# Eight chained graph layers per pair of graphs: the loop written out, and the incidence product as one 258-column matmul per graph

## The chip, the cores and the metric

One core of one Trainium2 chip runs the whole program. The metric is device time in microseconds of one execution, from the first to the last instruction of the program with what lies around them; the median of several executions counts.

## What is computed

There are 128 graphs of 128 nodes with 256 features; the weights are shared. Cut to what matters, one graph goes through four layers, each followed by a residual sum and a LayerNorm:

```python
H   = (adj != 0)                      # incidence, 128 x 128
w   = adj[0]                          # weight of each hyperedge
Dn  = 1 / (H @ w);  Be = 1 / H.sum(axis=0)     # node and edge degrees, 0 where the sum is 0
G   = diag(Dn) @ H @ diag(Be) @ H.T            # used twice by layer 1
x = LN(x + (G @ LN(relu(G @ x @ W1.T + b1)) @ W2.T + b2 + x))
x = LN(x + relu(concat(x, adj @ x / rowsum(adj)) @ W.T))
x = LN(x + gcn3(x, adj))              # three products adj @ (x @ W) + b, relu between
x = LN(x + relu(adj @ x @ K) * mask)
```

The change touches how `G` is made. Products are done in float32: an operand is split into a rounded part (`_hi`) and the rest (`_lo`), and three products of the parts (float32r) stand for one float32 product.

## The kernel before, in words

Graphs are worked on in 64 pairs. Every engine has its own instruction stream, written by hand, and semaphores say when one engine may go on. The work of one pair is cut into stages, and a step `n` runs stages of six pairs at once: `LAG` gives how many steps behind its pair a stage runs (`G`, `Tr`, `Gx` of pair n; `R`, `P`, `GP` of pair n-1; `xT`, `XAB`, `AXB` of pair n-2; and so on up to `F`, the last norm, of pair n-5; `prep` prepares the incidence of pair n+1). `steps` (line 184) runs `fill` for the first three steps, `body` for steps 3 to 7, a hardware loop of 13 rounds with four steps in each (8 to 59), and `body` again for steps 60 to 68.

The stages that the text below speaks of, in the order in which each engine issues them in a step:

- **TensorE (PE)**: `R` (product with W1), `G` (line 307: four matmuls of 130 columns, two halves of `BH` for each graph, into one PSUM bank), `xT` (transpose of x1; waits for `n1.done`), `H2W`, `Ax2`, `XAB`, `H1`, `AP3` (line 467; writes PSUM bank 7, which `G` uses too, so it waits for `gd_made`), `P`, `Tr`, `AXB`, `H1W`, `Ax3`, `Gx`, `GP` (line 377; waits for `p_made`), `H2`, `TK`.
- **VectorE (DVE)**: `make_x1` (line 850), the splits `x1T_lo`, `h2w_lo`, `ax_lo` (line 817), then the degrees of pair n mixed with `prep` of pair n+1 (lines 879 to 928: `dn_max`, `HT`, `dn_inv`, `ht_count`, `dinv`, the rounded weight column of `BH`, `be`, `Gd`, and the split of the reciprocal `be_parts`), then the third norm's sum `n_s` (line 1133, after `AP3`), its statistics, `n_shift` (line 847), then `h_var` and `h_veps` of the wide norm (lines 945 and 948), `p_f` (line 964, signals `p_made`), `agg`, more splits and statistics.
- **ScalarE (ACT)**: applies norms (`x`, line 586), relu of `R` (`r_f`), rounds `x1T_hi`, `r_hi`, `h2w_hi`, `r_hi`, `ax_hi` (line 567), `sq`, copies of the adjacency, `xbw_hi` and `xa`, then relu and rounding of `H1` (`h_f` line 591, `h_hi`), the root of norm 3, its application, the root of norm 4, `h_mean` (line 649).
- **GpSimd (POOL)**: the masked `n_s` (line 1274), `r_lo` twice (line 1213), `sq` twice (lines 1219 and 1221), `A_lo`, `n_s` (line 1282), `h_lo` (line 1205), `BH` twice (line 1233, `make_BH`), `x2c` (line 1293), `xb` (line 1243), and later a second `h_lo`.

`h_veps` is an operation on 128x2 elements whose two inputs and output lie in SBUF.

Of the kernel before, what the change touches and what calls it, by code (L numbers as in the profile page):

```python
# [25 lines left out]
            H2W=6, H1W=6, G=7, AP3=7, Ax3=7)  # L26
BANKS = 8
FILL = 3
UNROLL = 4
FIRST_IN_LOOP = 8  # L30


def build(nc, x, adjT, w1T, w2T, wab, v1, v2, v3, wk, columns, rows, eye, out):
# [3 lines left out]
    assert (C, GP_, D, DH) == (128, 2, 256, 512) and NP % UNROLL == 0 and NP > FIRST_IN_LOOP  # L37
    END = NP + LAG["F"]

    with ExitStack() as ctx:  # L40
# [32 lines left out]
        be_r, be_parts = sb("be_r", [2], F32R), sb("be_parts", [2, 2])  # L73

        BH = sb("BH", [2, 2, C + 2], F32R)
        dn_max, dn_inv, dinv = sb("dn_max", [2]), sb("dn_inv", [2]), sb("dinv", [2])
        Gd = sb("Gd", [2, C])
# [60 lines left out]
        dn_1, dn_2, dn_3, gd_made = sem("dn_1"), sem("dn_2"), sem("dn_3"), sem("gd_made")  # L138
# [19 lines left out]
        def begun(pair):  # L158

            return not isinstance(pair, int) or pair >= 0  # L160

        def upto(pair):

            return min(pair, NP - 1) + 1 if isinstance(pair, int) else pair + 1

        def first(n, j):

            return isinstance(n, int) and n == j

        def active(stage, n):  # L170
            return not isinstance(n, int) or 0 <= n - LAG[stage] < NP

        def bank(stage, pair):

            filling = isinstance(pair, int)
            if filling and stage == "Tr" and pair in (1, 2):
                return 3
            if filling and stage == "GP" and pair == 0:
                return 2
            if filling and stage == "xT" and pair == 0:  # L180
                return 6
            return BANK[stage]

        def steps(eng, fill, body):

            stop = NP - UNROLL
            fill()
            for n in range(FILL, FIRST_IN_LOOP):
                body(n, n)
# [23 lines left out]
        def _(sp):  # L213
# [33 lines left out]
            def body(n, k):  # L247
                if not isinstance(n, int) or n + 2 < NP:
                    input_free(n - 2)
                    if isinstance(n, int):  # L250
                        load(n + 2)
                    else:
                        sp.dma_start(at_in[:, (k + 2) % RING],
                                     adjT[bass.ds(n + 2, 1)].rearrange("a p g c -> p (a g) c")
                                     ).then_inc(at_loaded[(k + 2) % RING], 16)
                        sp.dma_start(x_in[:, (k + 2) % RING],
                                     x[bass.ds(n + 2, 1)].rearrange("a p g c -> p (a g) c")
                                     ).then_inc(x_loaded[(k + 2) % RING], 16)
                if active("F", n):
                    p = n - LAG["F"]  # L260
                    sp.wait_ge(n4.done, upto(p))
                    src = x4[(k - LAG["F"]) % 2]
                    if isinstance(p, int):
                        sp.dma_start(out[p], src[:]).then_inc(stored[(k - 5) % 2], 16)
                    else:
                        sp.dma_start(out[bass.ds(p, 1)].rearrange("a p g c -> p (a g) c"),
                                     src[:]).then_inc(stored[(k - 5) % 2], 16)

            steps(sp, fill, body)
# [5 lines left out]
        def _(pe):  # L275
# [82 lines left out]
            def P(n, k):  # L358
# [39 lines left out]
            def XAB(n, k):  # L398
# [162 lines left out]
            steps(pe, fill, body)  # L561
# [3 lines left out]
        def _(act):  # L565
# [99 lines left out]

            def split_w1(h):
# [4 lines left out]
            def fill():  # L671
                act.wait_ge(consts_step, 1)
                act.activation(h_std[:, 0:1], eps_c[:], ACT.Sqrt).then_inc(table_loaded, 1)
                act.wait_ge(table_loaded, 1)
                act.wait_ge(columns_loaded, 16)
# [3 lines left out]
                split_w1(1)  # L679

# [7 lines left out]
                copy_A(1, 1)  # L688
                act.wait_ge(wab_loaded, 16 * KD)
# [20 lines left out]
                out_XAB(2, 2)  # L710
                for dst, src in ((v_s[2], v_f[2]), (wk_s, wk_f)):
# [4 lines left out]
            def body(n, k):  # L716
# [94 lines left out]
            steps(act, fill, body)  # L811
# [3 lines left out]
        def _(dve):  # L815
# [60 lines left out]
            g_dn = psum[:, BANK["G"], 0:2 * (C + 2)].rearrange("p (g c) -> p g c", g=2)  # L876
            dn = g_dn[:, :, C]
# [9 lines left out]
            def degree_inverse(n, k):  # L887
                dve.wait_ge(dn_2, upto(n))
                dve.scalar_tensor_tensor(out=dinv[:], in0=dn, scalar=0.0, in1=dn_inv[:],
                                         op0=ALU.is_gt, op1=ALU.mult).then_inc(dn_3, 1)  # L890

            def make_Gd(n, k):
# [3 lines left out]
                dve.tensor_tensor(Gd[:], g_dn[:, :, 0:C], bc(dinv[:], [C, 2, C], 2), ALU.mult).then_inc(gd_made, 1)  # L896
# [18 lines left out]
            def edge_inverse(n, k):  # L915
                q = n + 1
                w = at_in[:, (k + 1) % RING, :, 0:1]
# [3 lines left out]
                dve.reciprocal(be_parts[:, 1, :], be[:]).then_inc(be_made, 1)  # L921
                dve.wait_ge(w_hi, upto(q))
                dve.tensor_tensor(BH[:, 1, :, C:C + 1], w, f(BH[:, 0, :, C:C + 1]), ALU.subtract).then_inc(w_lo, 1)
                dve.wait_ge(be_made, upto(q))
                dve.tensor_copy(be_r[:], be_parts[:, 1, :]).then_inc(be_hi, 1)
                dve.wait_ge(be_hi, upto(q))
                dve.tensor_copy(be_parts[:, 0, :], f(be_r[:]))
                dve.tensor_tensor(be_parts[:, 1, :], be_parts[:, 1, :], f(be_r[:]), ALU.subtract).then_inc(be_lo, 1)
# [82 lines left out]
            def fill():  # L1011
# [75 lines left out]
            def body(n, k):  # L1087
# [32 lines left out]
                if active("prep", n):  # L1120
                    w_high_edge_max(n, k)
# [77 lines left out]
            steps(dve, fill, body)  # L1199
# [3 lines left out]
        def _(pool):  # L1203
# [97 lines left out]
            steps(pool, fill, body)  # L1301
# [42 lines left out]
```

## Time and profile before

| | |
|---|---|
| median of 3 runs | 1470.65 us (1470.1 to 1474.69) |
| time of the profiled execution | 1472.7 us |
| its span, first to last instruction | 1470.8 us |
| granted TensorE clock, mean | 0.99 |
| busy: PE, PEld, DVE, ACT, POOL | 97%, 92%, 78%, 71%, 60% |

PE is the matmul engine and PEld its weight loads, which overlap the matmuls; busy time is a share of the span. Matmul records are longer than the distance between two matmuls, since they are pipelined: what a matmul costs in a row of them is read from start to start. A step is one pass through all the stages, so a step's length times 64 is nearly the whole time.

### The profile page before, as it was taken

The numbers are of one execution on the slowest core, as the hardware profiler recorded it, in microseconds if no ns is written. First come the engines' busy times: TensorE is split into PE (matmuls) and PEld (weight loads), VectorE is DVE, ScalarE is ACT, GpSimd is POOL, SyncE is SP. The second block draws the span as 40 slices with busy tenths as digits, with TensorE's granted clock in tenths as the row PEclk, the third lists the DMA queues.
The fourth block names the chain that finished last, engine by engine and source line by source line (L and its number), as shares of the span: only waits on it lengthen the run. The fifth ranks groups of instructions, "written<-read, shape, count | busy, mean of one in ns | idle before, by whom it ended". The sixth has DMA issues, their size and how long they took to land. (4 is left out here: it accounts for less than half of the span.)

```text
span 1470.8 us, 34536 instructions
## 1 busy us (share of the span) xinstructions
PE 1420.3 (97%) x10896; PEld 1355.6 (92%) x10896; DVE 1151.5 (78%) x4066; ACT 1051.4 (71%) x2378; POOL 889.0 (60%) x840
## 2 busy tenths in 40 slices
PE   6899999999999999999999999999999999999974
PEld 6799999999999999999999999999999999999973
DVE  6678878878878888788788788788787887887663
ACT  3577777777777777777777777777777767777853
POOL 4565675675575576566566566566566566567532
PEclk9999999999999999999999999999999999999997
DMA  4001101101101101101101101100100110110000
GB/s 135 23 12 37 37 20 37 36 18 36 36 18 36 36 18 36 36 18 36 36 18 36 36 19 34 36 25 29 36 28 25 36 30 23 36 36 9 16 15 22
DMA packets 29819, 45.45 MB, mean 31 GB/s; under 512 B 3408, under 2 KB 12240, under 8 KB 29776
## 3 DMA queue, kind: packets, MB, share of 16 engines
q1 hardware_dynamic: 29776, 44.91, 9.7%
q8 instruction: 22, 0.36, 0.1%
q14 instruction: 21, 0.17, 0.0%
HBM read 28.12 MB, written 16.78 MB: 31 GB/s over the span
## 5 line engine op out<-in xcount | busy, mean ns | idle before, releaser
L1205 POOL TENSOR_TENSOR h_lo<-h_f,h_hi 128x512 fp32r<-128x512 f32 x128 | 165.2, 1291 | 339.9 <-ACT h_hi L567 339.9
L586 ACT ACTIVATE x<-n_s,n_shift,n_rstd 128x256 f32<-128x256 f32 x384 | 208.6, 591 | 65.9 <-DVE n_shift L847 63.1
L825 DVE BATCH_NORM_STATS2 n_st<-n_s 128x6 f32<-128x256 f32 x512 | 188.1, 409 | 7.6 <-POOL n_s L1282 5.2
L581 ACT ACTIVATE n_std<-n_mv,eps_c 128x2 f32<-128x2 f32 x256 | 74.8, 292 | 158.9 <-DVE n_mv L830 158.8
L1213 POOL TENSOR_TENSOR r_lo<-r_f,r_hi 128x512 fp32r<-128x512 f32 x128 | 164.0, 1304 | 38.2 <-ACT r_hi L567 38.1
L1274 POOL TENSOR_TENSOR n_s<-tk,mask 128x512 f32<-128x512 f32 x64 | 66.7, 1042 | 168.4 <-issue 82.6
L279 PE MATMUL psum<-v_hi,h_hi 128*128 128x256 f32 x512 | 149.4, 292 | 4.9 <-issue 4.9
L591 ACT ACTIVATE h_f<-psum,columns 128x256 f32<-128x256 f32 x256 | 107.6, 472 | 54.2 <-PE psum L279 54.2
L279 PE MATMUL psum<-w2c_hi,r_hi 128*128 128x258 f32 x512 | 145.0, 283 | 0.9 <-POOL r_lo L1213 0.9
L279 PE MATMUL psum<-v_lo,h_hi 128*128 128x256 f32 x512 | 145.3, 284 | 0.0
L279 PE MATMUL psum<-w2c_hi,r_lo 128*128 128x258 f32 x512 | 144.8, 283 | 0.0
L279 PE MATMUL psum<-v_hi,h_lo 128*128 128x256 f32 x512 | 144.8, 283 | 0.0
L279 PE MATMUL psum<-w2c_lo,r_hi 128*128 128x258 f32 x512 | 144.8, 283 | 0.0
L279 PE MATMUL psum<-gx_hi,w1T_hi 128*128 128x256 f32 x512 | 143.9, 281 | 0.0
L279 PE MATMUL psum<-A_f,x 128*128 128x128 f32 x1024 | 137.7, 278 | 5.9 <-ACT x L586 4.8
L279 PE MATMUL psum<-gx_lo,w1T_hi 128*128 128x256 f32 x512 | 143.3, 280 | 0.0
L279 PE MATMUL psum<-gx_hi,w1T_lo 128*128 128x256 f32 x512 | 143.3, 280 | 0.0
L279 PEld LDWEIGHTS psum<-A_f,x 128*128 128x128 f32 x1024 | 127.3, 194 | 6.5 <-ACT x L586 5.2
L817 DVE TENSOR_TENSOR ax_lo<-psum,ax_hi 128x512 fp32r<-128x512 f32 x128 | 87.8, 686 | 27.1 <-ACT ax_hi L567 27.1
L279 PE MATMUL psum<-wab_hi,x1T_hi 128*128 128x512 f32 x256 | 107.4, 419 | 0.0
L279 PEld LDWEIGHTS psum<-v_hi,h_hi 128*128 128x128 f32 x512 | 97.8, 191 | 5.5 <-issue 5.5
L591 ACT ACTIVATE r_f<-psum,columns 128x256 f32<-128x256 f32 x256 | 99.1, 463 | 4.1 <-PE psum L279 4.1
(146 smaller groups left out, 5113.5 us busy)
## 6 DMA issues: line engine op xcount, KB each, us to landing
x_in<-x_in_dram SPq DMA_DIRECT2D x64, 256.0 KB, 2.7
out<-x SPq DMA_DIRECT2D x64, 256.0 KB, 2.0
at_in<-adjT SPq DMA_DIRECT2D x64, 128.0 KB, 2.1
x<-v_in SPq DMA_DIRECT2D x3, 256.0 KB, 5.9
n_s<-w2T_in SPq DMA_DIRECT2D x2, 256.0 KB, 3.2
r_f<-w1T_in SPq DMA_DIRECT2D x2, 256.0 KB, 4.7
h_f<-wab_in SPq DMA_DIRECT2D x2, 256.0 KB, 5.9
rows<-rows_in SPq DMA_DIRECT2D x1, 256.0 KB, 5.9
```

Source lines behind the costliest of these rows:

```text
L279: return pe.matmul(o, a, b, start=start, stop=stop)
L581: act.activation(nm.std[:], nm.mv[:, :, 1], ACT.Sqrt, bias=eps_c[:, 0:1]).then_inc(nm.rooted, 1)
L586: last = act.activation(dst[:, g, :], nm.s[:, g, :], ACT.Identity, scale=nm.rstd[:, g:g + 1], bias=nm.shift[:, g:g + 1])
L591: return act.activation(dst[:, m].rearrange("p g c -> p (g c)"), psum[:, BANK[stage] + extra, (m % 2) * 2 * C:(m % 2 + 1) * 2 * C], ACT.Re ...
L817: return dve.tensor_tensor(dst[1][:], src, f(dst[0][:]), ALU.subtract).then_inc(signal, 1)
L825: last = dve.bn_stats(nm.st[:, g, :], nm.s[:, g, :])
L1205: return pool.tensor_tensor(dst[1][:], src, f(dst[0][:]), ALU.subtract).then_inc(signal, 1)
L1213: pool.tensor_tensor(r_s[1][:, half], r_f[:, half], f(r_s[0][:, half]), ALU.subtract).then_inc(r_lo[h], 1)
L1274: pool.tensor_tensor(n4.s[:], tk[:], bc(mask[:], [C, 2, D], 2), ALU.mult).then_inc(tk_masked, 1)
```

## The change

1. **Straight line.** The loop in `steps` is gone; all steps from 3 to 68 are written out for each engine, and counts that came from registers are constants.
2. **One incidence matmul per graph.** `BH` holds, for each graph, `[H*Be_hi | H*Be_rest | w_hi | w_lo]`, 258 columns. PE multiplies it by `HT` once and leaves the four parts unsummed, the two graphs in banks 5 and 7 (6 and 7 for pair 2). Bank 5 belongs to `P` otherwise, so `G` waits for `p_made` of pair n-2 and `P` for `gd_made` of pair n.
3. **Sums on VectorE.** `dn` is the sum of the last two columns (a new `tensor_reduce`), `dn_max` and `dinv` read it from SBUF, and `Gd` comes from one operation that scales the low half (`Gl`) and two that add the scaled high half.
4. **Rounding moves.** The rounded weight column and the rounded reciprocal `be_r` are made by ScalarE (`round_edges`, between `xa` and the relu of `H1`), the rests `w_lo` and `be_rest` by GpSimd in `make_BH`.

```diff
-            with eng.Fori(FIRST_IN_LOOP, stop - UNROLL + 1, UNROLL) as base:
-                for k in range(UNROLL):
-                    body(base + k, k)
...
+            for n in range(FILL, END):
                 body(n, n)
...
             def G(n, k):
...
+                if begun(p - 2) and not first(n, 2):
+                    pe.wait_ge(p_made, upto(p - 2))
                 if begun(p - 5):
                     pe.wait_ge(ax3_lo, upto(p - 5))
                 for g in range(2):
-                    o = psum[:, BANK["G"], g * (C + 2):(g + 1) * (C + 2)]
-                    mm(o, HT[:, g, :], BH[:, 0, g, :], True, False)
-                    last = mm(o, HT[:, g, :], BH[:, 1, g, :], False, True)
+                    last = mm(psum[:, bank("G", p)[g], 0:2 * C + 2], HT[:, g, :], BH[:, g, :], True, True)
...
             def P(n, k):
...
+                if not first(n, 2):
+                    pe.wait_ge(gd_made, upto(n))
...
+            def round_edges(n, k):
+                q = n + 1
+                act.wait_ge(at_loaded[(k + 1) % RING], at_count(q, k + 1))
+                if begun(n):
+                    act.wait_ge(pe_did["G"], upto(n))
+                copy(BH[:, :, 2 * C:2 * C + 1], at_in[:, (k + 1) % RING, :, 0:1]).then_inc(w_hi, 1)
+                act.wait_ge(be_made, upto(q))
+                if begun(q - 1):
+                    act.wait_ge(bh_made, upto(q - 1))
+                copy(be_r[:], be_inv[:]).then_inc(be_hi, 1)
...
             def degree_max(n, k):
                 dve.wait_ge(pe_did["G"], upto(n))
-                dve.tensor_scalar(dn_max[:], dn, TINY, None, ALU.max).then_inc(dn_1, 1)
+                dve.tensor_reduce(dn[:], out_G(n, 2 * C, 2 * C + 2), AX_X, ALU.add).then_inc(dn_0, 1)
+                dve.wait_ge(dn_0, upto(n))
+                dve.tensor_scalar(dn_max[:], dn[:], TINY, None, ALU.max).then_inc(dn_1, 1)
...
-                dve.scalar_tensor_tensor(out=dinv[:], in0=dn, scalar=0.0, in1=dn_inv[:],
+                dve.scalar_tensor_tensor(out=dinv[:], in0=dn[:], scalar=0.0, in1=dn_inv[:],
...
-                dve.tensor_tensor(Gd[:], g_dn[:, :, 0:C], bc(dinv[:], [C, 2, C], 2), ALU.mult).then_inc(gd_made, 1)
+                dve.tensor_tensor(Gl[:], out_G(n, C, 2 * C), bc(dinv[:], [C, 2, C], 2), ALU.mult).then_inc(gl_made, 1)
+                dve.wait_ge(gl_made, upto(n))
+                for g in range(2):
+                    last = dve.scalar_tensor_tensor(out=Gd[:, g, :], in0=psum[:, bank("G", n)[g], 0:C],
+                                                    scalar=dinv[:, g:g + 1], in1=Gl[:, g, :],
+                                                    op0=ALU.mult, op1=ALU.add)
+                last.then_inc(gd_made, 1)
...
             def make_BH(n, k):
                 q = n + 1
-                pool.wait_ge(be_lo, upto(q))
+                pool.wait_ge(w_hi, upto(q))
+                pool.tensor_tensor(BH[:, :, 2 * C + 1:2 * C + 2], at_in[:, (k + 1) % RING, :, 0:1],
+                                   f(BH[:, :, 2 * C:2 * C + 1]), ALU.subtract).then_inc(w_lo, 1)
+                pool.wait_ge(be_hi, upto(q))
+                pool.tensor_tensor(be_rest[:], be_inv[:], f(be_r[:]), ALU.subtract).then_inc(be_lo, 1)
                 if begun(n):
                     pool.wait_ge(pe_did["G"], upto(n))
-                for h in range(2):
-                    last = pool.tensor_tensor(BH[:, h, :, 0:C], f(HT[:]), bc(be_parts[:, h, :], [C, 2, C], 2),
-                                              ALU.mult)
-                last.then_inc(bh_made, 1)
+                pool.tensor_tensor(BH[:, :, 0:C], f(HT[:]), bc(f(be_r[:]), [C, 2, C], 2), ALU.mult)
+                pool.wait_ge(be_lo, upto(q))
+                pool.tensor_tensor(BH[:, :, C:2 * C], f(HT[:]), bc(be_rest[:], [C, 2, C], 2),
+                                   ALU.mult).then_inc(bh_made, 1)
```

Three places show what moves. On VectorE, between `ax_lo` and the third norm's sum `n_s`, a step had these rows:

```order
L817 TENSOR_TENSOR ax_lo<-psum,ax_hi 128x512
L881 TENSOR_SCALAR dn_max<-psum 128x2
L903 TENSOR_SCALAR HT<-at_in 128x256
L885 RECIPROCAL dn_inv<-dn_max 128x2
L907 TENSOR_REDUCE ht_count<-HT 128x2
L889 SCALAR_TENSOR_TENSOR dinv<-psum,dn_inv 128x2
L911 CAST BH<-at_in 128x2
L913 TENSOR_SCALAR be<-ht_count 128x2
L896 TENSOR_TENSOR Gd<-psum,dinv 128x256
L921 RECIPROCAL be_parts<-be 128x2
L923 TENSOR_TENSOR BH<-at_in,BH 128x2
L925 CAST be_r<-be_parts 128x2
```

(`COPY be_parts<-be_r` and one more subtraction follow ahead of `n_s`.) Now it has these:

```order
L811 TENSOR_TENSOR ax_lo<-psum,ax_hi 128x512
L876 TENSOR_REDUCE dn<-psum 128x2
L878 TENSOR_SCALAR dn_max<-dn 128x2
L906 TENSOR_SCALAR HT<-at_in 128x256
L882 RECIPROCAL dn_inv<-dn_max 128x2
L910 TENSOR_REDUCE ht_count<-HT 128x2
L886 SCALAR_TENSOR_TENSOR dinv<-dn,dn_inv 128x2
L915 TENSOR_SCALAR be<-ht_count 128x2
L893 TENSOR_TENSOR Gl<-psum,dinv 128x256
L896 SCALAR_TENSOR_TENSOR Gd<-psum,dinv,Gl 128x128 x2
L922 RECIPROCAL be_inv<-be 128x2
L1126 TENSOR_TENSOR n_s<-psum,x2c 128x512
```

Five operations left, `dn` and two halves of `Gd` came, and `dn_max` and `dinv` no longer read PSUM.

On ScalarE, between `xa` and the root of the third norm, the two small copies are new:

```order
L546 ACTIVATE xa<-psum 128x512
L546 ACTIVATE BH<-at_in 128x2
L546 ACTIVATE be_r<-be_inv 128x2
L570 ACTIVATE h_f<-psum,columns 128x256 x2
L546 ACTIVATE h_hi<-h_f 128x512
L560 ACTIVATE n_std<-n_mv,eps_c 128x2
```

`h_f` and `h_hi` now stand behind `be_r`, which waits for VectorE's `be_inv`.

On GpSimd, between `n_s` and `xb` of a step, two operations on 128x2 elements are new ahead of the two large `BH`:

```order
L1279 TENSOR_TENSOR n_s<-n_s,x 128x512
L1198 TENSOR_TENSOR h_lo<-h_f,h_hi 128x512
L1223 TENSOR_TENSOR BH<-at_in,BH 128x2
L1226 TENSOR_TENSOR be_rest<-be_inv,be_r 128x2
L1229 TENSOR_TENSOR BH<-HT,be_r 128x2x128
L1231 TENSOR_TENSOR BH<-HT,be_rest 128x2x128
L1290 TENSOR_TENSOR x2c<-x,rows 128x512
L1240 TENSOR_TENSOR xb<-x_in,b2half 128x512
```

`x2c` and `xb` follow them in the same queue.

## Rows read from the trace of the kernel before

**Rows 1.** The page's first part: busy time, share and count of each engine.
```profile
PE 1420.3 (97%) x10896; PEld 1355.6 (92%) x10896; DVE 1151.5 (78%) x4066; ACT 1051.4 (71%) x2378; POOL 889.0 (60%) x840
```
**Rows 2.** Waits, 176 to 1330 us: us in total, times, longest.
```profile
PEld psum L279 <- DVE p_f L964: 10.6, 52, 0.3
ACT x L586 <- issue: 2.9, 12, 0.3
```
**Rows 3.** Timeline of POOL, one step: start us, us, line, operation [idle before <-releaser].
```profile
691.49 2.55 POOL L1213 TENSOR_TENSOR r_lo<-r_f,r_hi 128x512 fp32r<-128x512 f32 x2 [0.67 <-ACT r_hi L567]
694.01 1.33 POOL L1219 TENSOR_TENSOR sq<-sq 128x512 f32<-128x512 f32 x1
...
696.11 0.74 POOL L1205 TENSOR_TENSOR A_lo<-at_in,A_hi 128x256 fp32r<-128x256 f32 x1
...
698.07 1.31 POOL L1205 TENSOR_TENSOR h_lo<-h_f,h_hi 128x512 fp32r<-128x512 f32 x1
699.32 1.21 POOL L1233 TENSOR_TENSOR BH<-HT,be_parts 128x256 fp32r<-128x256 f32 x2
...
701.70 1.30 POOL L1243 TENSOR_TENSOR xb<-x_in,b2half 128x512 f32<-128x512 f32 x1
...
713.32 1.29 POOL L1213 TENSOR_TENSOR r_lo<-r_f,r_hi 128x512 fp32r<-128x512 f32 x1 [0.42 <-ACT r_hi L567]
```
**Rows 4.** Timeline of DVE, the same step.
```profile
694.57 0.15 DVE L889 SCALAR_TENSOR_TENSOR dinv<-psum,dn_inv 128x2 f32<-128x2 f32 x1
694.63 0.73 DVE L911 CAST BH<-at_in 128x2 fp32r<-128x2 f32 x1
...
695.35 0.41 DVE L896 TENSOR_TENSOR Gd<-psum,dinv 128x256 f32<-128x256 f32 x1
...
696.89 0.69 DVE L1133 TENSOR_TENSOR n_s<-psum,x2c 128x512 f32<-128x512 f32 x1
...
700.09 0.45 DVE L847 SCALAR_TENSOR_TENSOR n_shift<-n_mv,n_rstd 128x2 f32<-128x2 f32 x1
...
702.21 0.81 DVE L948 SCALAR_TENSOR_TENSOR h_veps<-h_var,eps_c 128x2 f32<-128x2 f32 x1
...
703.49 0.88 DVE L964 SCALAR_TENSOR_TENSOR p_f<-psum,h_rstd,betaW 128x256 f32<-128x256 f32 x2
...
710.11 0.73 DVE L857 TENSOR_SCALAR x<-n_s,n_mv,n_rstd 128x256 f32<-128x256 f32 x2
```
**Rows 5.** Timelines of POOL and of DVE in step 63, which has no `make_BH`.
```profile
1379.54 1.30 POOL L1243 TENSOR_TENSOR xb<-x_in,b2half 128x512 f32<-128x512 f32 x1
...
1381.30 0.16 DVE L948 SCALAR_TENSOR_TENSOR h_veps<-h_var,eps_c 128x2 f32<-128x2 f32 x1
```
**Rows 6.** Timeline of POOL over the end of a loop round: `r_lo` of two steps.
```profile
230.67 2.56 POOL L1213 TENSOR_TENSOR r_lo<-r_f,r_hi 128x512 fp32r<-128x512 f32 x2 [0.42 <-ACT r_hi L567]
...
252.93 2.55 POOL L1213 TENSOR_TENSOR r_lo<-r_f,r_hi 128x512 fp32r<-128x512 f32 x2 [0.65 <-ACT r_hi L567]
```
**Rows 7.** Timeline of PE: stages `G`, `xT`, `AP3` and the start of `P`.
```profile
710.51 0.56 PE L279 MATMUL psum<-BH,HT 128*128 128x130 f32 x4
710.91 0.65 PE L394 MATMUL psum<-ident,x 128*128 128x128 f32 x4
...
717.95 0.28 PE L279 MATMUL psum<-h2w_hi,A_hi 128*128 128x256 f32 x1
...
718.66 0.28 PE L279 MATMUL psum<-w2c_hi,r_hi 128*128 128x258 f32 x1
718.78 0.28 PE L279 MATMUL psum<-w2c_lo,r_hi 128*128 128x258 f32 x1
```
**Rows 8.** Timeline of ACT: relu and rounding of `H1`, and a small operation.
```profile
696.15 0.84 ACT L591 ACTIVATE h_f<-psum,columns 128x256 f32<-128x256 f32 x2 [0.34 <-PE psum L279]
697.03 0.63 ACT L567 ACTIVATE h_hi<-h_f 128x512 fp32r<-128x512 f32 x1
...
701.84 0.15 ACT L649 ACTIVATE h_mean<-psum 128x2 f32<-128x2 f32 x1
```

More of the change, by code:

```diff
@@ L25 @@
 BANK = dict(R=0, Ax2=0, Tr=0, GP=0, H1=1, Gx=1, XAB=2, AXB=2, TK=2, H2=3, xT=4, P=4,
-            H2W=6, H1W=6, G=7, AP3=7, Ax3=7)
+            H2W=6, H1W=6, G=(5, 7), AP3=7, Ax3=7)
 BANKS = 8
 FILL = 3
-UNROLL = 4
-FIRST_IN_LOOP = 8
 def build(nc, x, adjT, w1T, w2T, wab, v1, v2, v3, wk, columns, rows, eye, out):
@@ L36, in build @@
     KD, KH = D // C, DH // C
-    assert (C, GP_, D, DH) == (128, 2, 256, 512) and NP % UNROLL == 0 and NP > FIRST_IN_LOOP
+    assert (C, GP_, D, DH) == (128, 2, 256, 512) and NP % 2 == 0 and NP > 8
     END = NP + LAG["F"]
@@ L72, in build @@
         ht_count, be = sb("ht_count", [2]), sb("be", [2])
[L73 to L77, printed above, removed]
+        be_inv, be_r, be_rest = sb("be_inv", [2]), sb("be_r", [2], F32R), sb("be_rest", [2])
+        BH = sb("BH", [2, 2 * C + 2], F32R)
+        dn, dn_max, dn_inv, dinv = sb("dn", [2]), sb("dn_max", [2]), sb("dn_inv", [2]), sb("dinv", [2])
+        Gl, Gd = sb("Gl", [2, C]), sb("Gd", [2, C])
         GT = [sb(f"GT{b}", [2, C]) for b in range(2)]
@@ L137, in build @@
             sem(s) for s in ("ht_made", "ht_counted", "be_max", "be_made", "be_hi", "be_lo", "bh_made"))
-        dn_1, dn_2, dn_3, gd_made = sem("dn_1"), sem("dn_2"), sem("dn_3"), sem("gd_made")
+        dn_0, dn_1, dn_2, dn_3, gl_made, gd_made = (sem(s) for s in ("dn_0", "dn_1", "dn_2", "dn_3", "gl_made", "gd_made"))
         w_hi, w_lo, gt_made, gx_hi, gx_lo = (sem(s) for s in ("w_hi", "w_lo", "gt_made", "gx_hi", "gx_lo"))
@@ L158, in begun, with steps @@
         def begun(pair):
-            return not isinstance(pair, int) or pair >= 0
+            return pair >= 0
         def upto(pair):
-            return min(pair, NP - 1) + 1 if isinstance(pair, int) else pair + 1
+            return min(pair, NP - 1) + 1
         def first(n, j):
-            return isinstance(n, int) and n == j
+            return n == j
         def active(stage, n):
-            return not isinstance(n, int) or 0 <= n - LAG[stage] < NP
+            return 0 <= n - LAG[stage] < NP
         def bank(stage, pair):
-            filling = isinstance(pair, int)
-            if filling and stage == "Tr" and pair in (1, 2):
-                return 3
[L178 to L181, printed above, removed]
+            if stage == "G" and pair == 2:
+                return 6, 7
+            if stage == "Tr" and pair in (1, 2):
+                return 3 * pair
+            if stage == "GP" and pair == 0:
+                return 2
+            if stage == "xT" and pair == 0:
+                return 3
             return BANK[stage]
-        def steps(eng, fill, body):
-            stop = NP - UNROLL
+        def steps(fill, body):
             fill()
-            for n in range(FILL, FIRST_IN_LOOP):
-                body(n, n)
-            with eng.Fori(FIRST_IN_LOOP, stop - UNROLL + 1, UNROLL) as base:
-                for k in range(UNROLL):
-                    body(base + k, k)
-            for n in range(stop, END):
+            for n in range(FILL, END):
                 body(n, n)
         def at_count(p, k):
-            if isinstance(p, int):
-                return 16 * (p // RING + 1)
-            return (p + (RING - k % RING)) * (16 // RING)
+            return 16 * (p // RING + 1)
         def f(ap):
@@ L247, in body @@
             def body(n, k):
-                if not isinstance(n, int) or n + 2 < NP:
+                if n + 2 < NP:
                     input_free(n - 2)
[L250 to L258, printed above, removed]
+                    load(n + 2)
                 if active("F", n):
@@ L261, in body @@
                     sp.wait_ge(n4.done, upto(p))
[L262 to L269, printed above, removed]
+                    sp.dma_start(out[p], x4[p % 2][:]).then_inc(stored[p % 2], 16)
+            steps(fill, body)
             for j in range(2):
@@ L389, in xT @@
                 pe.wait_ge(n1.done, upto(p))
-                if not first(n, 2):
+                if first(n, 2):
+                    pe.wait_ge(betaW_made, 1)
+                else:
                     pe.wait_ge(p_made, upto(p))
@@ L559, in body @@
                     TK(n, k)
-            steps(pe, fill, body)
+            steps(fill, body)
         @block.scalar
@@ L674, in fill @@
                 act.wait_ge(table_loaded, 1)
+                round_edges(-1, -1)
                 act.wait_ge(columns_loaded, 16)
@@ L679, in fill @@
                 split_w1(1)
+                round_edges(0, 0)
                 relu_r(1, 1, 0)
@@ L688, in fill @@
                 copy_A(1, 1)
+                round_edges(1, 1)
                 act.wait_ge(wab_loaded, 16 * KD)
@@ L742, in body @@
                     out_XAB(n, k)
+                if active("prep", n):
+                    round_edges(n, k)
                 if active("H1", n):
@@ L782, in body @@
                     p = n - 5
-                    if not isinstance(p, int):
-                        act.wait_ge(stored[(k - 5) % 2], (p - (k - 5) % 2) * 8)
-                    elif p >= 2:
+                    if p >= 2:
                         act.wait_ge(stored[p % 2], 16 * (p // 2))
@@ L809, in body @@
                     root(n1, n - 1)
-            steps(act, fill, body)
+            steps(fill, body)
         @block.vector
@@ L920, in edge_inverse @@
                     dve.wait_ge(bh_made, upto(q - 1))
[L921 to L928, printed above, removed]
+                dve.reciprocal(be_inv[:], be[:]).then_inc(be_made, 1)
             def prep(n, k):
@@ L1197, in body @@
                     shift(n2, n - 2)
-            steps(dve, fill, body)
+            steps(fill, body)
         @block.gpsimd
@@ L1299, in body @@
                     lo(h2_s, h2_f[:], h2_lo)
-            steps(pool, fill, body)
+            steps(fill, body)
 def kernel(x, adj, L0_gnn_W1, L0_gnn_b1, L0_gnn_gamma, L0_gnn_beta, L0_gnn_W2, L0_gnn_b2, L1_gnn_W,
```

18 lines of the change are left out of this document (7 added, 11 removed).

## The prediction

> **What bounds the kernel now.** The page's first part comes first [rows 1]: PE is busy for 97% of the span, so it looks as if matmuls set the time. The waits of the steady part contradict it [rows 2]: in 52 steps of 52, PE's weight load waits for `p_f`, 10.6 us in all, 0.20 us a step. A unit that waits every step for something of its own step is following, not leading. What leads is found by going back from `p_f` in the timelines. Step time, from one `r_lo` to the next, is 713.32 - 691.49 = 21.83 us [rows 3]. From `r_lo` on POOL works without a gap up to the end of `xb` at 703.00, which is 11.51 us. On DVE `h_veps`, 2 elements per partition, starts at 702.21 and takes 0.81 us [rows 4]: it ends at 703.02, 0.02 us behind `xb`. No semaphore joins the two. In step 63, where POOL has no `BH` to make, `xb` is over at 1380.84, `h_veps` starts at 1381.30 and takes 0.16 us [rows 5]. So a DVE operation with two operands in SBUF waits for the POOL operation that is running. `n_shift` shows the same (it ends at 700.54, the second `BH` at 700.53) and so does the `CAST` of 2 elements, which ends at 695.36 with POOL's first `sq` at 695.34; `dinv`, which reads PSUM, takes 0.15 us in the middle of that `sq` [rows 3, 4].
>
> This closes a ring: POOL 11.51 us from `r_lo` to `xb`, then `h_veps`, then 10.30 us (703.02 to 713.32) of DVE and ACT in a row, through `p_f`, statistics and ACT's roundings, to the next `r_lo`. The two legs make up the step, and PE has no part in them. What lengthens POOL's leg lengthens the step; what shortens PE does not.
>
> **The change part by part.** Durations are those of the profiled execution, 1472.7 us, which is 2.05 us over the median of the runs; the sum is made on it and moved down by 2.05.
>
> *Loop.* A step that contains the end of a round takes 252.93 - 230.67 = 22.26 us [rows 6], 0.43 us more than another. There are 13 rounds, so 12 ends: -5.2 us. ACT shows part of it, 0.24 us of waiting for nothing visible 12 times [rows 2]. Steps 4 to 7 and 60 to 68 are straight code already and have no longer steps, so I put nothing against it.
>
> *PE.* `G` goes from 0.40 us (710.51 to 710.91) to two matmuls at 0.12 us each, as those of 258 columns are spaced [rows 7]: 0.16 us saved a step, 10.2 us in 64. I cost it at nothing: behind `G` stands `xT`, and its operand `x` is finished at 710.84, just ahead of `xT`'s start at 710.91 [rows 4, 7]. PE then waits there for DVE. The new waits of `G` and `P` are for things that earlier stages of PE waited for already.
>
> *DVE.* Five small operations go. But `CAST` only stood waiting for POOL's `sq`, and in its place stand `dinv`, now with two SBUF operands, and `be`; they can't be done before 695.36 either. Then `Gl`, 0.41 us as `Gd` has now, and two operations of 128 columns: two of 256 in `p_f` take 0.88 us, so an estimate of 0.6. `Gd` is ready at about 696.5 and not at 695.76 [rows 4], 0.7 us later; `be_inv` follows at 696.6. What is late: `AP3`, which started at 695.95 (717.95 a step later [rows 7]) and waits for `Gd`; so `n_s` goes from 696.89 to about 697.65 and `n_shift` from 700.09 to about 700.85. That delay is covered as long as `h_veps` still comes before the end of `xb`.
>
> *ACT.* The copy to `be_r` waits for `be_inv`, takes some 0.15 us as `h_mean` does, and the relu of `H1` stands behind it: `h_f` starts at 696.75, not 696.15, and `h_hi` ends at 698.26, not 697.66 [rows 8]. POOL would take `h_lo` at 698.07 [rows 3]; it now starts at about 698.33. On the ring: +0.26 us.
>
> *POOL.* Two operations on 2 elements come into the leg. From 256 elements (0.74 us) and 512 (1.31 us) the line goes down to 0.17 us at 2 [rows 3]; starts overlap a little, so 0.15 us each, +0.30. The ends are 0.05 us each, an issue alone, and 0.74, the nearest row as it stands; I stay near the line, since both its rows lie on the same kind of operation.
>
> Sum: 0.26 + 0.30 = 0.56 us for each of the 59 steps, 4 to 62, that make `BH`: +33.0 us. Does `h_veps` still meet `xb`? The second `BH` now ends at 701.09, `n_shift` at 700.85 waits for it, so all behind moves by 0.55 us as `xb` does, and `h_veps` finds it running. 1472.7 - 5.2 + 33.0 = 1500.5, and less 2.05: **1498 us**. Within this case the POOL operations at 0.05 us and no late `h_lo` would give 1471, and each at 0.25 us 1510.
>
> **The rivals.**
>
> *PE is the bound after all* (not slower). Then 64 x 0.16 and the loop go off: 1470.65 - 10.2 - 5.2 = 1455. For it: 97% [rows 1]. The Trainium skill (Perfetto Trace Analysis, Identifying the Most-Contended Engine) warns of matmul busy time and would look at the share of weight loads instead, which is 92% here; by that rule too PE is the one to shorten, and the same 1455 comes out. Against it: the wait for `p_f` in every step, and the ring that closes without PE. It decides if the two new POOL operations find room, and the ring has none.
>
> *The loop alone* (not slower). If POOL's additions vanish, or the ring has another 0.5 us that I don't see, only the ends of the rounds go: 1470.65 - 5.2 = 1465.5, 0.35% below.
>
> *`h_veps` gets in ahead of `xb`* (faster). If `n_shift` came before the second `BH`, at 700.45, `h_veps` would find `x2c` ending and pass; the leg loses `xb`, and PE's slack of 0.20 + 0.16 us a step is what can be gained: 59 x 0.36 = 21 us, so 1444. Against it: `n_shift` comes at 700.85 and would have to come 0.4 us sooner.
>
> *`n_shift` misses the second `BH`* (slower still). If it comes after 701.09, or POOL is 0.25 us less late than I think, it waits for `x2c`, to 702.0 or 702.3; `h_veps` then comes 1.67 us later, free, and ends 0.9 to 1.1 us later than now: 1519 to 1532. The distance is 0.24 us.
>
> *`HT` loses its turn.* `dn_max` now reads SBUF and waits for the second `r_lo` to end, with `HT` behind it and POOL's `sq` ready too. If `sq` goes first, `HT` waits its 1.3 us and `be_inv` comes 0.6 to 1.3 us later still; with `h_lo` behind it the step is 1.2 to 1.9 us longer, 1536 to 1577. Now, `HT` runs at once where `r_lo` ends. The Trainium skill (SBUF — State Buffer, Who interferes with whom) says that the pair of ports is locked for a whole instruction and that the order of issue decides; by that rule alone POOL's `sq`, the older, would win and this case would hold. No row here has this meeting with a long operation, so it gets a small chance.
>
> **How the numbers follow.** Forecast 0.56, `n_shift` missing 0.12, loop alone 0.09, PE 0.07, `h_veps` passing 0.06, `HT` 0.06; 0.04 for no change by other causes. A measurement here can tell about 0.3%, 4.4 us, from nothing. Faster: PE, passing and most of the loop alone, 0.20. Within 0.3%: the rest of that, the other causes and the lowest end of the forecast, 0.07. Slower: 0.73. The range leaves out PE, passing and `HT`, and takes in the loop alone and `n_shift` missing: 1464 to 1534. The forecast's own range is 1477 to 1510.
>
> **What would show it.** In the timeline of POOL two short rows ahead of `BH`, `h_lo` waiting about 0.2 us for `h_hi`, and `r_lo` to the end of `xb` at about 12.07 us; steps of 22.4 us without a longer fourth; `h_veps` at about 0.8 us, still ending with `xb`; `AP3` waiting for `Gd`, and PE's share of busy time lower though it has less to do. I am wrong if the step is not longer than 21.83 us, if `h_veps` is short, or if PE waits for neither `Gd` nor `p_f`.

## The result and the profile after

The changed kernel takes **1501.17 us** (median of 4 runs, 1500.73 to 1502.0) against 1470.38 us (4 runs, 1469.92 to 1474.69) for the kernel before on the same chip: ratio 1.0201, 95% interval 1.0187 to 1.0215, so 30.8 us slower. The forecast was 1498 in 1464 to 1534. The profiled execution took 1500.79 us with a span of 1499.0 us.

The page's first part, and the queues that load instructions:

```profile
PE 1421.3 (95%) x10768; PEld 1342.3 (90%) x10768; DVE 1126.0 (75%) x3936; ACT 1061.2 (71%) x2506; POOL 913.4 (61%) x968
...
q8 instruction: 89, 1.46, 0.4%
q14 instruction: 84, 0.69, 0.2%
```

Against [rows 1], PE issues 128 matmuls fewer, is busy as long as before and has a lower share; POOL has 128 instructions and 24.4 us more. The written-out programs load 2.15 MB of instructions. Now one step, first POOL's timeline:

```profile
705.43 2.55 POOL L1206 TENSOR_TENSOR r_lo<-r_f,r_hi 128x512 fp32r<-128x512 f32 x2 [0.42 <-ACT r_hi L546]
707.94 1.42 POOL L1212 TENSOR_TENSOR sq<-sq 128x512 f32<-128x512 f32 x1
...
710.13 0.72 POOL L1198 TENSOR_TENSOR A_lo<-at_in,A_hi 128x256 fp32r<-128x256 f32 x1
...
712.27 1.29 POOL L1198 TENSOR_TENSOR h_lo<-h_f,h_hi 128x512 fp32r<-128x512 f32 x1 [0.16 <-ACT h_hi L546]
713.52 0.20 POOL L1223 TENSOR_TENSOR BH<-at_in,BH 128x2 fp32r<-128x2 f32 x1
713.67 0.20 POOL L1226 TENSOR_TENSOR be_rest<-be_inv,be_r 128x2 f32<-128x2 f32 x1
713.82 0.61 POOL L1229 TENSOR_TENSOR BH<-HT,be_r 128x256 fp32r<-128x256 f32 x1
714.39 0.61 POOL L1231 TENSOR_TENSOR BH<-HT,be_rest 128x256 fp32r<-128x256 f32 x1
714.96 1.28 POOL L1290 TENSOR_TENSOR x2c<-x,rows 128x512 f32<-128x512 f32 x1
716.20 1.29 POOL L1240 TENSOR_TENSOR xb<-x_in,b2half 128x512 f32<-128x512 f32 x1
...
727.80 1.30 POOL L1206 TENSOR_TENSOR r_lo<-r_f,r_hi 128x512 fp32r<-128x512 f32 x1 [0.34 <-ACT r_hi L546]
```

From `r_lo` to `r_lo` the step is 22.37 us, where it was 21.83 [rows 3]. Counted from `r_lo`, `h_lo` starts at 6.84 us (6.58 before), the first large `BH` at 8.39 (7.83), and `xb` ends at 12.06 (11.51): 0.26 us by `h_lo`, 0.30 us by two small operations that start 0.15 us apart. The rest of the step, 717.49 to 727.80, is 10.31 us, as long as before. The same step on DVE:

```profile
707.68 0.34 DVE L878 TENSOR_SCALAR dn_max<-dn 128x2 f32<-128x2 f32 x1
707.93 0.28 DVE L906 TENSOR_SCALAR HT<-at_in 128x256 fp32r<-128x256 f32 x1
708.13 0.15 DVE L882 RECIPROCAL dn_inv<-dn_max 128x2 f32<-128x2 f32 x1
...
708.58 0.80 DVE L886 SCALAR_TENSOR_TENSOR dinv<-dn,dn_inv 128x2 f32<-128x2 f32 x1
...
709.88 0.61 DVE L896 SCALAR_TENSOR_TENSOR Gd<-psum,dinv,Gl 128x128 f32<-128x128 f32 x2
...
711.62 0.69 DVE L1126 TENSOR_TENSOR n_s<-psum,x2c 128x512 f32<-128x512 f32 x1 [1.06 <-PE psum L257]
...
714.82 0.20 DVE L841 SCALAR_TENSOR_TENSOR n_shift<-n_mv,n_rstd 128x2 f32<-128x2 f32 x1
716.50 0.16 DVE L939 SCALAR_TENSOR_TENSOR h_var<-psum,h_mean 128x2 f32<-128x2 f32 x1 [1.48 <-ACT h_mean L628]
716.69 0.81 DVE L942 SCALAR_TENSOR_TENSOR h_veps<-h_var,eps_c 128x2 f32<-128x2 f32 x1
...
717.92 0.14 DVE L841 SCALAR_TENSOR_TENSOR n_shift<-n_mv,n_rstd 128x2 f32<-128x2 f32 x1
717.98 0.88 DVE L958 SCALAR_TENSOR_TENSOR p_f<-psum,h_rstd,betaW 128x256 f32<-128x256 f32 x2
```

`h_veps` again lasts 0.81 us and ends (717.50) with `xb` (717.49). `dinv` has grown from 0.15 us [rows 4] to 0.80 and ends at 709.38 with `sq` (709.36): with both inputs in SBUF, it waits for POOL. Two inputs are not the whole test: `dn_max`, a `TENSOR_SCALAR` with one input in SBUF, ends at 708.02 with the second `r_lo` (707.98), while `dn_inv`, a `RECIPROCAL` with one, takes 0.15 us in the middle of `sq`. And the waits, 176 to 1360 us (total, times, longest):

```profile
PEld psum L257 <- issue: 33.0, 53, 0.7
ACT be_r L546 <- DVE be_inv L922: 32.0, 53, 0.7
PE psum L257 <- DVE Gd L896: 23.5, 53, 0.5
```

PE's 0.2 us a step behind `p_f` [rows 2] has become a wait of 0.44 us for `Gd` in each of 53 steps, ahead of `AP3`. (The first row is the weight load of the same `AP3`, 0.62 us a step.)

### The profile page after: what moved, and what is told of

Read it like the earlier page. It is cut to its first block and busy times, and to the rows that moved or that the text cites. A ratio compares the mean times of both kernels' runs of the same rounds, so it can differ in the third digit from the quotient of the medians.

```text
span 1499.0 us, 33594 instructions
## 1 busy us (share of the span) xinstructions
PE 1421.3 (95%) x10768; PEld 1342.3 (90%) x10768; DVE 1126.0 (75%) x3936; ACT 1061.2 (71%) x2506; POOL 913.4 (61%) x968
## 5 line engine op out<-in xcount | busy, mean ns | idle before, releaser
L257 PE MATMUL psum<-wab_lo,x1T_hi 128*128 128x512 f32 x256 | 101.2, 395 | 0.0
```

Of the source, the lines that this page charges most:

```text
L257: return pe.matmul(o, a, b, start=start, stop=stop)
```

## Experiments

**Straight loop alone** (b_straight): the kernel before with only its loop written out.

```diff
-            with eng.Fori(FIRST_IN_LOOP, stop - UNROLL + 1, UNROLL) as base:
-                for k in range(UNROLL):
-                    body(base + k, k)
...
+            for n in range(FILL, END):
                 body(n, n)
```

> The kernel before with the loop written out and nothing else. Ring theory (POOL's leg and the port that DVE and POOL share set the step): only the 12 ends of rounds go, 0.43 us each, 5.2 us, so about 1465 us, with every step at 21.82 us. PE theory (the matmuls set the step): the same 5 us at most. Should straight code wait for its instructions, it would be 1470 or more and the steps would be uneven.

1468.77 us (10 runs, 1465.86 to 1470.73) against 1471.98: ratio 0.9975, 0.996 to 0.9989. The medians differ by 3.2 us, and the time is 3.8 us over the 1465 expected. The `r_lo` of the fourth and the 59th step, here and then in the kernel before, show part of the reason:

```profile
82.41 2.55 POOL L1207 TENSOR_TENSOR r_lo<-r_f,r_hi 128x512 fp32r<-128x512 f32 x2 [3.76 <-ACT r_hi L561]
...
1282.44 2.54 POOL L1207 TENSOR_TENSOR r_lo<-r_f,r_hi 128x512 fp32r<-128x512 f32 x2 [0.42 <-ACT r_hi L561]
```

```profile
78.02 2.56 POOL L1213 TENSOR_TENSOR r_lo<-r_f,r_hi 128x512 fp32r<-128x512 f32 x2 [3.76 <-ACT r_hi L567]
...
1283.19 2.56 POOL L1213 TENSOR_TENSOR r_lo<-r_f,r_hi 128x512 fp32r<-128x512 f32 x2 [0.42 <-ACT r_hi L567]
```

Between them lie 1200.03 us against 1205.17: the loop ends were worth 5.14 us. But in the profiled execution, at 1470.61 us one of the slower of the ten, the steady part began 4.4 us later: from 20 to 45 and from 45 to 70 us its mean granted clock was 0.79 and 0.81, and 0.93 in both before, so it spent more of that stretch at 1.2 GHz. Why stayed open, and the other nine executions have no trace.

**Two more small POOL operations** (a_pool2), between the large `BH` operations.

```diff
+        spare = [sb(f"spare{j}", [2]) for j in range(2)]
...
+                for j in range(2):
+                    pool.tensor_tensor(spare[j][:], be_inv[:], f(be_r[:]), ALU.subtract)
```

> The changed kernel with two more operations on 128x2 elements on POOL, between the two large BH; their results are not used. Ring theory: each is 0.15 us from start to start, POOL's leg grows by 0.30 us, 59 steps, +18 us: about 1519 us. PE theory, and the theory that the later Gd (through AP3 and the third norm) sets the step: POOL has 39% idle time, so no change, 1501 us.

1520.06 us (ratio 1.0331, 1.0302 to 1.036). The step is 22.66 us, 0.29 more than after, and POOL's timeline has the size of one such operation again, 0.15 us (701.77 to 702.07 for two):

```profile
701.77 0.34 POOL L1232 TENSOR_TENSOR spare<-be_inv,be_r 128x2 f32<-128x2 f32 x2
702.07 0.61 POOL L1234 TENSOR_TENSOR BH<-HT,be_rest 128x256 fp32r<-128x256 f32 x1
```

What lengthens POOL's leg lengthens the step by as much.

**Incidence matmuls twice** (a_pe2): PE does its two 258-column matmuls a second time.

```diff
-                for g in range(2):
+                for g in (0, 1, 0, 1):
```

> The changed kernel with both incidence matmuls issued twice, the second time over the first result: PE has 0.24 us more work in a step. Ring theory: PE waits about 0.6 us for p_f and 0.45 us for Gd in a step, so no change, 1501 us, within 2. PE theory: 64 x 0.24 = +15 us, 1516.

1502.3 us (1.0211, 1.0183 to 1.0239), and the step is 22.36 us: 0.24 us of PE work a step costs nothing. PE waits for `x` between `G` and `xT` anyway, so `xT` now follows `G` after 0.49 us instead of 0.41; the rest comes out of the wait for `Gd`, 18.2 us in 53 steps instead of 23.5. PE is busy 95% of the span and is not the bound. Had it been, this kernel would be some 15 us slower.

**Inverse degrees rounded behind `h_hi`** (a_act): ACT rounds `h` first, so that `h_lo` need not wait.

```diff
-                if active("prep", n):
-                    round_edges(n, k)
                 if active("H1", n):
...
+                if active("prep", n):
+                    round_edges(n, k)
```

> The changed kernel with ACT's two small copies behind the rounding of H1 (h_hi) and not ahead of its relu. POOL's h_lo then no longer waits, 0.20 us of its leg. Ring theory has two outcomes: -0.20 us in 59 steps, about 1489 us, if n_shift still meets the second BH; but n_shift starts at 714.82 and that BH would now end at 714.80, and if n_shift meets x2c in its place it ends 1.0 us later, h_veps comes after xb is done and ends 0.36 us later than now, about 1522 us. PE theory: 1501. Theory of the later Gd: 1501, as Gd does not move.

1525.65 us (1.0368, 1.0339 to 1.0396): the expected cliff, 24 us slower though POOL's leg is shorter (`r_lo` 695.51, `xb` over at 707.37: 11.86 us). DVE's timeline shows why; `x2c` ran from 704.83 to 706.12 and `xb` to 707.37:

```profile
704.89 1.25 DVE L841 SCALAR_TENSOR_TENSOR n_shift<-n_mv,n_rstd 128x2 f32<-128x2 f32 x1
707.63 0.16 DVE L939 SCALAR_TENSOR_TENSOR h_var<-psum,h_mean 128x2 f32<-128x2 f32 x1 [1.48 <-ACT h_mean L628]
707.82 0.16 DVE L942 SCALAR_TENSOR_TENSOR h_veps<-h_var,eps_c 128x2 f32<-128x2 f32 x1
```

The third norm's `n_shift` came 0.06 us behind the start of `x2c`, lasted until it ended, and delayed ACT's `x` and `h_mean` and so `h_veps`, which then was free. The step is 22.77 us.

**`x2c` held for that `n_shift`** (a_act2): the run above with one wait more.

```diff
+                if active("AP3", n):
+                    pool.wait_ge(n3.shifted, upto(n - 4))
                 if active("x2", n):
```

> The run at 1525.65 (ACT rounds the inverse edge degrees behind h) with one wait more: POOL does not start x2c before DVE's first n_shift is done. There n_shift (704.89) came 0.06 us behind x2c's start (704.83) and waited 1.25 us for it. Theory of the lock: x2c starts at 704.89 + 0.14 + 0.08 = 705.11, 0.28 us later than before, n_shift is free; POOL's leg from r_lo to the end of xb is 11.86 + 0.28 = 12.14 us against 12.06 in the changed kernel, and h_veps waits for xb again: 1501 + 59 x 0.08 = 1506 us (1495 to 1512), some 20 us faster by a wait that is added. If n_shift's lateness had another cause: 1525 to 1542.

1505.87 us (1.0222, 1.02 to 1.0245), 20 us faster by a wait that was added. `n_shift` takes 0.13 us at 718.99, `x2c` starts at 719.20, `xb` ends at 721.75 and `h_veps` (720.80, 0.97 us long) at 721.77; from `r_lo` at 709.62 the leg is 12.13 us, as expected.

**`xb` held for `h_veps`** (a_hold, on the changed kernel; b_hold, on the straight loop).

```diff
                 if active("GP", n):
+                    pool.wait_ge(hve, upto(n - 1))
                     make_xb(n, k)
```

> The changed kernel with one wait added and nothing removed: POOL does not start xb before DVE's h_veps is done. Ring theory (the step is POOL's leg from r_lo to the end of xb plus the leg from the end of h_veps to the next r_lo, and h_veps is held until xb ends): h_veps now starts when it is ready, 0.1 us behind h_var at 716.69, with x2c over at 716.24, and ends near 716.85 instead of 717.50. The second leg starts 0.65 us earlier in each of 59 steps: 1501 - 38 = 1463 us; xb ends later, which nobody in that leg waits for. The theory that PE, or the later Gd, sets the step: the added wait can only delay POOL, so 1501 or up to 1520 (xb ending 0.3 us later in every step).

> The kernel with the loop written out (1468.8), two matmuls a graph as before, and the same added wait of POOL for h_veps ahead of xb. Ring theory: this leg too gets 0.65 us shorter, but PE with its two matmuls more has only some 0.2 us a step left before it becomes the bound: 1468.8 - 59 x 0.2 = 1457 us, and no lower than 1430 if PE had all the room. The theory that PE sets the step already: 1469. The theory that the wait merely delays POOL: 1475 to 1490.

Both expectations failed: 1512.16 us (1.027, 1.0249 to 1.0292) and 1477.83 us (1.0029, 1.0017 to 1.004), slower than without the wait. DVE's timeline of a_hold, where `xb` ran from 721.30 to 722.57:

```profile
721.06 0.16 DVE L942 SCALAR_TENSOR_TENSOR h_veps<-h_var,eps_c 128x2 f32<-128x2 f32 x1
...
721.64 0.95 DVE L841 SCALAR_TENSOR_TENSOR n_shift<-n_mv,n_rstd 128x2 f32<-128x2 f32 x1
722.51 0.86 DVE L958 SCALAR_TENSOR_TENSOR p_f<-psum,h_rstd,betaW 128x256 f32<-128x256 f32 x2
```

`h_veps` is free, but `xb`, started behind it, now meets the next operation with two operands in SBUF, the fourth norm's `n_shift`, and `p_f` stands behind that. The same lock had only found another holder: the step is 22.53 us, 0.16 longer, because `xb` now ends later. b_hold shows the same (`n_shift` 726.11, 0.95 us; step 21.97 against 21.82).

**`xb` held for both** (a_hold2, b_hold2).

```diff
                     pool.wait_ge(hve, upto(n - 1))
+                    if active("F", n):
+                        pool.wait_ge(n4.shifted, upto(n - 5))
                     make_xb(n, k)
```

> The changed kernel, and POOL holds xb back until DVE has done h_veps and also the second n_shift (the one ahead of p_f). In the run with the first hold alone this n_shift met xb: 721.64, 0.95 us long, ended 722.59 with xb's end (721.30 + 1.27), and p_f behind it started at 722.51 instead of 721.7. Refined ring theory (whichever operation of DVE has two SBUF operands and meets xb waits for its end): n_shift takes 0.14 us again, p_f starts 0.81 us earlier, and the step is 22.53 - 0.81 = 21.72 us instead of the 22.37 of the changed kernel: 1501 - 59 x 0.65 = 1463 us (1455 to 1475). The theory that any wait which delays POOL's xb lengthens the step: slower than the first hold's 1512.

> The kernel with only the loop written out (1468.8) and both holds of xb. With the first hold alone n_shift took 0.95 us (726.11 to 727.06, xb until 727.04) and the time was 1477.8. Refined ring theory: the step falls from 21.97 by 0.81 to 21.16 us, below what PE needs with its two matmuls more (21.43 us in the rearranged kernel in which PE had no gap, plus 0.16): PE becomes the bound at 1446 + 59 x 0.16 = 1455 us. The theory of the delayed POOL: over 1478.

b_hold2: 1453.09 us (0.9865, 0.9843 to 0.9887), 1.3% faster than the kernel before with its own arithmetic. The step is 21.57 us and PE is busy without a gap, as the table of stretches shows (busy us, instructions; the granted clock, 1.00 or 2.4 GHz, is the third from the end):

```profile
400.00:800.00 400.00, 400.00 (x3151) 387.86 (x3150) 319.23 (x1164) 309.13 (x686) 257.49 (x244) 1.00 0.10 31
```

a_hold2: 1478.85 us (1.0041, 1.0027 to 1.0056), 22 us faster than the changed kernel and 16 short of the expectation. `n_shift` is free (707.60, 0.14 us); the step stops at 21.97 us, and PE still waits 19.8 us for `Gd` in 54 steps.

**`h_veps` off DVE** (a_veps): ACT clamps and adds the constant in the root.

```diff
+                act.wait_ge(hv, upto(n - 1))
+                act.activation(h_veps[:], h_var[:], ACT.Relu).then_inc(hve, 1)
...
-                act.activation(h_std[:], h_veps[:], ACT.Sqrt).then_inc(hstd, 1)
+                act.activation(h_std[:], h_veps[:], ACT.Sqrt, bias=eps_c[:, 0:1]).then_inc(hstd, 1)
...
-                dve.scalar_tensor_tensor(out=h_veps[:], in0=h_var[:], scalar=LN_EPS,
-                                         in1=eps_c[:].to_broadcast([C, 2]),
-                                         op0=ALU.add, op1=ALU.max).then_inc(hve, 1)
```

> The changed kernel with h_veps taken off DVE: ACT clamps h_var at zero and adds the small constant in its square root, one ACT operation of about 0.2 us more. No added wait anywhere. Ring theory: the second leg no longer starts at xb's end but at h_var's (716.60) plus the ACT operation; against h_veps' end at 717.50 and ACT's earlier start that is 0.6 us less in each of 59 steps: 1501 - 36 = 1465 us (1455 to 1475 by what the ACT operation costs). PE or Gd theory: 1501, or up to 1513 with ACT's 0.2 us added in each step.

1478.2 us (1.0039, 1.0027 to 1.0052): right in sign, 13 us short, and with 21.97 us the same step as a_hold2.

**All holds together** (a_both): ACT's order of a_act and the three waits of a_act2 and a_hold2.

> The changed kernel with its computation as it is, ACT's order as in the run above, x2c held back for the first n_shift, and xb for h_veps and the second n_shift. Ring theory: no operation of DVE waits for x2c or xb, so this ring no longer sets the step. What is left is dinv, which still waits some 0.65 us for sq and makes Gd late: PE is busy 21.43 us a step and waits up to 0.44 us for Gd. Between 1446 (PE never waits) and 1472 (it waits 0.44 us in 59 steps), 1460 us as the middle. If it stays at 1500, the ring theory is wrong.

1478.31 us (1.0037, 1.0024 to 1.0051), step 21.97 us a third time, and above the 1446 to 1472 expected. No DVE operation waits for `x2c` or `xb` any more. PE's timeline has what is left:

```profile
702.69 0.36 PE L257 MATMUL psum<-h2w_hi,A_hi 128*128 128x256 f32 x1 [0.37 <-DVE Gd L896]
```

**Rearranged** (a_best): `dinv` reads the sign of the degree from PSUM, and POOL makes `BH` behind `x2c` and the wait for `h_veps`.

```diff
-                dve.scalar_tensor_tensor(out=dinv[:], in0=dn[:], scalar=0.0, in1=dn_inv[:],
+                dve.scalar_tensor_tensor(out=dinv[:], in0=out_G(n, 2 * C, 2 * C + 1).rearrange("p g a -> p (g a)"), scalar=0.0, in1=dn_inv[:],
...
-                if active("prep", n):
-                    make_BH(n, k)
...
+                if active("GP", n):
+                    pool.wait_ge(hve, upto(n - 1))
+                if active("prep", n):
+                    make_BH(n, k)
                 if active("GP", n):
                     make_xb(n, k)
```

(and `round_edges` and `x2c` as in a_act2, `be` behind `Gd`.)

> The changed kernel with the order on three engines altered: ACT rounds h before the inverse edge degrees, so POOL's h_lo does not wait; POOL makes x2c (once n_shift is done), then waits for h_veps, and does BH and xb last; DVE's dinv takes the sign of the degree from the PSUM column of the rounded weight part alone (what is altered in the computation), so it has no pair of SBUF operands that waits for sq; the edge maximum moves behind Gd. Ring theory: POOL's four BH operations and xb, 2.7 us, leave the first leg, so the ring is far below the other limits and PE, some 21.2 to 21.4 us a step, becomes the bound: about 1438 us (1425 to 1455). PE theory: 1501. If BH, now last on POOL, comes too late for PE's matmul of the next step: 1500 or more.

1446.21 us (0.9819, 0.9799 to 0.984), the fastest of all. `dinv` is back at 0.15 us, and the `n_shift` of the second norm, which the paragraph behind the table comes to, takes 0.13:

```profile
704.89 0.15 DVE L886 SCALAR_TENSOR_TENSOR dinv<-psum,dn_inv 128x2 f32<-128x2 f32 x1
...
719.30 0.13 DVE L841 SCALAR_TENSOR_TENSOR n_shift<-n_mv,n_rstd 128x2 f32<-128x2 f32 x1
```

PE no longer waits for `Gd`, and it has no gap:

```profile
400.00:800.00 400.00, 400.00 (x3133) 386.71 (x3133) 313.09 (x1135) 309.97 (x727) 267.66 (x284) 1.00 0.10 31
```

The steps side by side, each the usual distance between starts of `r_lo` (such as 705.43 and 727.80):

| kernel | step, us | time, us | what ends the step |
|---|---|---|---|
| before | 21.82, every fourth 22.24 | 1470.38 | `h_veps` behind `xb` |
| straight loop alone | 21.82 | 1468.77 | the same |
| **changed** | 22.37 | 1501.17 | the same, POOL's leg 0.55 longer |
| a_pe2 | 22.36 | 1502.3 | the same |
| a_pool2 | 22.66 | 1520.06 | the same, 0.29 longer again |
| a_act / a_act2 | 22.77 / 22.44 | 1525.65 / 1505.87 | `n_shift` behind `x2c` / `h_veps` behind `xb` |
| a_hold / b_hold | 22.53 / 21.97 | 1512.16 / 1477.83 | `n_shift` behind `xb` |
| a_hold2, a_veps, a_both | 21.97 | 1478.85, 1478.2, 1478.31 | `Gd`, late through `dinv` behind `sq` and `n_shift` behind the second `h_lo` |
| b_hold2 | 21.57 | 1453.09 | PE, four incidence matmuls |
| a_best | 21.45 | 1446.21 | PE, two incidence matmuls |

That `Gd` ends the steps of 21.97 us is read from three different kernels that stop at the same step with PE's wait for `Gd` in each, and from a_best, where the wait is gone; a_best differs from a_both in `BH`'s place too, so `dinv` was not changed alone. Nor is `dinv` the only lock in these three. The `n_shift` of the second norm, 0.13 us long in the changed kernel, there ends with POOL's second `h_lo`, in every step; here POOL's row and DVE's in a_hold2:

```profile
712.65 1.29 POOL L1198 TENSOR_TENSOR h_lo<-h_f,h_hi 128x512 fp32r<-128x512 f32 x1 [3.50 <-ACT h_hi L546]
...
713.56 0.40 DVE L841 SCALAR_TENSOR_TENSOR n_shift<-n_mv,n_rstd 128x2 f32<-128x2 f32 x1
```

It lasts 0.40 us here, 0.31 in a_veps and 0.51 in a_both, and ACT's `x`, ahead of `r_f` and `r_hi`, starts 0.11 to 0.12 us behind its end in all three. So a second ring closes: `h_lo`, `n_shift`, ACT, `r_lo`, `sq`, `dinv`, `Gd`, and then PE without a gap from `AP3` to the product that feeds the next `h_f` and `h_lo`. In a_both it is 10.24 us from `h_lo` to `AP3` and 11.72 from there to the next `h_lo`. How much of the 0.52 us between 21.97 and 21.45 each of the two locks costs was not separated. (b_hold's 21.97 us has another cause, `n_shift`; the figure is the same by chance.)

## Why the prediction was right, step by step

- **The ring**: right. Its two legs make up 22.37 us, `xb` ends 12.06 us behind `r_lo` (12.07 forecast), and the other leg did not move. a_pool2 (POOL work costs all of itself) and a_pe2 (PE work costs nothing) separate it from the rival that PE is the bound, which falls. The Trainium skill (Perfetto Trace Analysis, Identifying the Most-Contended Engine) would have pointed at PE by its weight loads; they are at 90% of the span here, and 0.24 us more of matmuls a step changed nothing. In a_best and b_hold2, where the ring is open, PE is the bound.
- **POOL, +0.30**: right, 713.52 to 713.82. The value on the line between the rows held; the issue alone (0.05) and the nearest row (0.74) were both far off.
- **ACT, +0.26**: right. `h_f` starts 5.27 us behind `r_lo` (5.26 forecast) and `h_lo` 6.84 (6.84). POOL's own work also came 0.08 us later, because the first `sq` takes 1.42 us instead of 1.33; since `h_lo` waits for ACT anyway, that is not added.
- **Loop, -5.2**: 5.14 us in the steady part of b_straight. The whole kernel gained 3.2 us by its medians; the difference to the term was not foreseen, and in the one execution with a trace it lies ahead of the fourth step.
- **DVE, `Gd` 0.7 us later and covered**: right. `Gd` is ready 5.06 us behind `r_lo` (5.01 forecast), `n_shift` starts at 9.39 (9.36) and ends with the second `BH`. Covered it was only by the ring: with that open it is part of the next bound, at 21.97 us.
- **PE, 0.16 saved, costed at nothing**: right. In the changed kernel `xT` follows `G` after 0.41 us (725.05 to 725.46), as long as before, since it waits for `x`. Where PE is the bound, the two matmuls fewer go with 0.12 us a step (21.57 against 21.45) and 6.9 us in all.
- **Sum**: from the fourth to the 59th `r_lo` the changed kernel takes 1309.40 - 78.96 = 1230.44 us, 25.27 more than before: 55 x 0.55 = 30.2, less 5.1, and 0.2 of single longer steps. The rest of the span's 28.2 us is 0.9 us at the start and 2.0 at the end, where four more steps of 0.55 lie. The sum made on the profiled execution, 1500.5, met the 1500.79 of the changed kernel's. Most of the 3 us from 1498 to 1501.17 are the 2.05 that were then taken off: the profiled execution before lay that much over its median, that of the changed kernel lies 0.4 us under. The forecast's own lower end of 1477 stands in the prediction without a working; its low terms give the 1471 named there.
- **The other rivals.** `h_veps` did not get ahead of `xb`. `n_shift` did not miss the second `BH`: it came 0.18 us before its end (0.24 forecast), and a_act shows the cliff behind that edge, at 1525.65 us within the 1519 to 1532 given. `HT` did not lose its turn: it ran 0.28 us long behind `dn_max` (707.93) and was over before most of `sq`. The rule of the Trainium skill (SBUF — State Buffer, Who interferes with whom), read as if the longer waiting `sq` must go first, did not decide here; its other half, that a DVE operation with two SBUF inputs and a reading GpSimd operation exclude each other whole, is what `h_veps`, `dinv` and `n_shift` show in every step.

Where the study's own expectations failed (a_hold, b_hold, a_hold2, a_veps, a_both), the lock acted as said, but the next limit was not looked for: first the fourth norm's `n_shift`, 0.42 us behind the end of `h_veps`, then the ring through the second `h_lo` and `Gd`.

## What to carry to other kernels

A DVE operation of 0.15 us that lasts 0.8 us and ends with a POOL operation is waiting for it, without a semaphore and without a line among the waits; look for such ends before believing the busiest engine. Once such a meeting closes a ring, every operation on POOL's side costs its whole length, however small, and a shorter PE gives nothing. A wait that holds the long POOL operation back until all short DVE operations behind it are through can pay (15.7 us from b_straight to b_hold2), but list every DVE operation that can meet it in the stretch where it would then run, and the limit that comes next. In these traces the operations that were held up had two inputs in SBUF, or had one and were a `TENSOR_SCALAR` (`dn_max`) or a `CAST` [rows 4]; the `RECIPROCAL` `dn_inv`, with one, was not held up.

## What was not expected of the hardware

- Waits made kernels faster: 20 us in a_act2, 15.7 us in b_hold2.
- 0.06 us decides over 24 us: `n_shift` at 704.89 behind `x2c` at 704.83 in a_act.
- Two tiny POOL operations cost 0.15 us each from start to start, though each row shows 0.20 us busy.
- Instructions loaded rose from 0.53 MB (0.36 and 0.17) to 2.15 MB in the changed kernel and 2.13 in b_straight, whose steps stayed at the 21.82 us that steps inside the loop take. Single steps are some 0.2 us longer; their cause was not looked for.
